# Three extra expert tiles in the edge loop where there were two

## What was changed

A third extra tile is computed inside the loop, and the second moves: the extra tiles now stand ahead of turn 0, behind turn 7 and behind turn 14. `FA` goes from 40 to 41, so `route` has 8 tiles instead of 9, and of those 2 kept ones instead of 3. Each engine's loop over turns is cut at these places, and the counts that it waits for are raised by one tile per cut. VectorE has one more turn written out beside its loops.

```diff
-EXTRA = (0, 9)
+EXTRA = (0, 7, 14)
+NX_TILES = len(EXTRA)
 FA = LOOPED + len(EXTRA)
...
 # ScalarE (TensorE has the same)
-                with act.Fori(0, EXTRA[1]) as i:
-                    body(i, NE)
-                extra(1)
-                with act.Fori(EXTRA[1], FI - 1) as i:
-                    body(i, 2 * NE)
-                body(FI - 1, 2 * NE, last=True)
+                turns = EXTRA + (FI - 1,)
+                for x in range(NX_TILES):
+                    if x:
+                        extra(x)
+                    with act.Fori(turns[x], turns[x + 1]) as i:
+                        body(i, (x + 1) * NE)
+                body(FI - 1, NX_TILES * NE, last=True)
...
 # VectorE
-                with dve.Fori(1, EXTRA[1]) as i:
-                    body(i, NE)
-                extra(1)
-                body(EXTRA[1], 2 * NE, fresh=True)
-                with dve.Fori(EXTRA[1] + 1, KI) as i:
-                    body(i, 2 * NE)
-                body(KI, 2 * NE, keep=1)
+                turns = EXTRA + (KI,)
+                for x in range(NX_TILES):
+                    if x:
+                        extra(x)
+                        body(turns[x], (x + 1) * NE, fresh=True)
+                    if turns[x] + 1 < turns[x + 1]:
+                        with dve.Fori(turns[x] + 1, turns[x + 1]) as i:
+                            body(i, (x + 1) * NE)
+                body(KI, NX_TILES * NE, keep=1)
```

More of the change, by code:

```diff
@@ L148 @@
 LOOPED = STEPS * EP // NE
-EXTRA = (0, 9)
+EXTRA = (0, 7, 14)
+NX_TILES = len(EXTRA)
+assert EXTRA[0] == 0 and EXTRA[-1] * SETS * EP < 120
 FA = LOOPED + len(EXTRA)
@@ L1834, in _ @@
                 sp.sem_inc(S["yfree"], NE)
-                for lo, hi, before in ((0, EXTRA[1] * PER_LOOP, NE), (EXTRA[1] * PER_LOOP, NOUT, 2 * NE)):
-                    with sp.Fori(lo, hi) as i:
+                turns = EXTRA + (NOUT // PER_LOOP,)
+                for x in range(NX_TILES):
+                    before = (x + 1) * NE
+                    with sp.Fori(turns[x] * PER_LOOP, turns[x + 1] * PER_LOOP) as i:
                         for e in range(NE):
@@ L2056, in _ @@
                 KI = NOUT // PER_LOOP
-                with dve.Fori(1, EXTRA[1]) as i:
-                    body(i, NE)
-                extra(1)
-                body(EXTRA[1], 2 * NE, fresh=True)
-                with dve.Fori(EXTRA[1] + 1, KI) as i:
-                    body(i, 2 * NE)
-                body(KI, 2 * NE, keep=1)
+                turns = EXTRA + (KI,)
+                for x in range(NX_TILES):
+                    if x:
[5 more added lines that the diff above has]
+                body(KI, NX_TILES * NE, keep=1)
                 with dve.Fori(KI + 1, FI - 1) as i:
-                    body(i, 2 * NE, keep=2)
-                body(FI - 1, 2 * NE, last=True, keep=2)
+                    body(i, NX_TILES * NE, keep=2)
+                body(FI - 1, NX_TILES * NE, last=True, keep=2)
                 evacuate(STEPS - 1, SETS - 1)
                 for p in range(EP):
-                    output((STEPS - 1) * EP + p, ((SETS - 1) * EP + p) % NE, 2 * NE, LOOPED - 1)
+                    output((STEPS - 1) * EP + p, ((SETS - 1) * EP + p) % NE, NX_TILES * NE, LOOPED - 1)
                 left = dve.value_load(ed["left_i"][0:1, 0:1], min_val=0, max_val=1)
@@ L2183, in _ @@
                 step_destinations(0, 0, 0)
[L2184 to L2189, removed]
+                turns = EXTRA + (FI - 1,)
+                for x in range(NX_TILES):
+                    if x:
+                        extra(x)
+                    with pe.Fori(turns[x], turns[x + 1]) as i:
+                        body(i, (x + 1) * NE)
+                body(FI - 1, NX_TILES * NE, last=True)
                 for p in range(EP):
-                    down((STEPS - 1) * EP + p + 2 * NE, ((SETS - 1) * EP + p) % NE)
+                    down((STEPS - 1) * EP + p + NX_TILES * NE, ((SETS - 1) * EP + p) % NE)
                 left = pe.value_load(ed["left_i"][0:1, 0:1], min_val=0, max_val=1)
```

## The program it belongs to

```python
# M nodes, 4 experts, the 2 best of each node; agg comes from 131072 edges and one loop per node
ee = exp(e - e_max[dst]); denom = segment_sum(ee, dst)
agg = segment_sum(h[src] * (ee / denom[dst])[:, :, None], dst) + b_gat
scores = layernorm(agg, ln_gamma, ln_beta).reshape(M, HEADS, NUM_EXPERTS).mean(1)
topk_s, topk_i = top_k(scores, 2); w = softmax(topk_s)
for ei in range(NUM_EXPERTS):
    g = where(topk_i == ei, w, 0.0).sum(-1)
    out = out + g[..., None] * (gelu(x @ W1[ei] + b1[ei]) @ W2[ei] + b2[ei])
```

## Baseline

| | before |
|---|---|
| time, median of 3 runs | 2527.4 us (2527.25 to 2528.63) |
| profiled execution, its own time | 2529.14 us |
| its span in the trace | 2527.2 us |
| TensorE busy | 2126.1 us (84%) |
| VectorE busy | 1477.3 us (58%) |
| ScalarE busy | 1198.3 us (47%) |
| GpSimd busy | 1627.2 us (64%) |
| first and last gather of the edge loop | 1599.6 and 2359.1 us |

### Profiler output for the unedited kernel

How to read it: one execution, slowest core, us unless ns; L and a number is a source line. 1 busy time by engine, 2 the same in 40 slices (tenths; PEclk the granted TensorE clock), 3 DMA queues, 4 the chain that set the end, 5 groups by cost and what they waited for, 6 DMA issues and landing times. The chain is left out here.

```text
span 2527.2 us, 51348 instructions
## 1 busy us (share of the span) xinstructions
PE 2126.1 (84%) x16664; PEld 1973.4 (78%) x16664; DVE 1477.3 (58%) x4180; ACT 1198.3 (47%) x2838; POOL 1627.2 (64%) x1661
## 2 busy tenths in 40 slices
PE   6768888888799699999766679598888998888988
PEld 5657787888788599999766668587777887777878
DVE  8867756655454466666673236455555465455596
ACT  6333334444443633333333325366656676666462
POOL 7167777766665277777777730577777777777250
PEclk9999889999999899999878778799999999999999
DMA  3143344445444566665633343222122122211345
GB/s 114 59 125 99 99 154 156 152 145 185 151 137 147 181 181 189 189 190 176 206 96 105 103 118 110 16 39 36 34 37 36 31 41 36 34 18 10 107 157 195
DMA packets 181711, 277.66 MB, mean 110 GB/s; under 512 B 67654, under 2 KB 135684, under 8 KB 180388
## 3 DMA queue, kind: packets, MB, share of 16 engines
q0 software_dynamic: 67088, 138.05, 21.0%
q1 hardware_dynamic: 86280, 130.11, 15.9%
q10 hardware_dynamic: 28172, 7.34, 1.4%
HBM read 204.27 MB, written 71.11 MB: 109 GB/s over the span
## 5 line engine op out<-in xcount | busy, mean ns | idle before, releaser
L1854 POOL DMA_INDIRECT nrow<-node_tab,eidx x608 | 575.4, 946 | 203.4 <-issue 183.5
L781 PE MATMUL ps_agg<-oh,msg 128*128 128x128 f32 x3840 | 552.1, 305 | 154.3 <-DMA msg<-table,src_i 149.2
L781 PEld LDWEIGHTS ps_agg<-oh,msg 128*128 128x128 f32 x3840 | 526.4, 218 | 185.6 <-issue 145.6
L889 POOL DMA_INDIRECT msg<-table,src_i x488 | 481.4, 986 | 190.8 <-issue 142.0
L1187 POOL DMA_INDIRECT msg<-table,src_i x472 | 468.9, 994 | 205.2 <-issue 139.5
L2155 PE MATMUL ps_ey<-big,ehid 128*128 128x256 f32 x1280 | 309.6, 385 | 77.6 <-DVE y_keep L2017 77.6
L856 ACT ACTIVATE oh<-iota,nrel 128x128 f32<-128x128 f32 x488 | 156.1, 391 | 402.7 <-PE ps_agg L781 395.6
L2147 PE MATMUL ps_eh<-agg,big 128*128 (+1 forms) x2560 | 324.3, 281 | 24.4 <-PEq L2105 22.4
L2147 PEld LDWEIGHTS ps_eh<-agg,big 128*128 128x128 f32 x2560 | 309.3, 194 | 36.0 <-PEq L2105 22.5
L1159 ACT ACTIVATE oh<-iota,nrel 128x128 f32<-128x128 f32 x472 | 150.7, 390 | 372.6 <-PE ps_agg L781 366.1
L2155 PEld LDWEIGHTS ps_ey<-big,ehid 128*128 128x128 f32 x1280 | 231.1, 190 | 113.9 <-DVE y_keep L2017 81.3
(11 more groups left out here) (301 smaller groups left out, 3259.6 us busy)
## 6 DMA issues: line engine op xcount, KB each, us to landing
a_tab<-big SPq DMA_DIRECT2D x9, 3136.0 KB, 11.4
big<-a_tab SPq DMA_DIRECT2D x63, 448.0 KB, 3.7
msg<-table,src_i POOLq DMA_INDIRECT x960, 2.9
yx_dram<-y_keep SPq DMA_DIRECT2D x120, 128.0 KB
table<-x_sb SPq DMA_DIRECT2D x14, 896.0 KB, 4.1
agg<-yx_dram SPq DMA_DIRECT2D x11, 1024.0 KB, 7.1
nrow<-node_tab,eidx POOLq DMA_INDIRECT x608
x_sb<-in_x ACTq DMA_DIRECT2D x2, 3072.0 KB
```

Source lines behind the costliest of these rows:

```text
L781: last = t_.matmul(ps[:, h * WIN:(h + 1) * WIN], msg[:, t, h * P:(h + 1) * P], oh[:, t, :], start=(t == 0), stop=(t == GT - 1), skip_group ...
L889: nc.gpsimd.indirect_dma_start(msg[s][:, t, :], None, g["table1"], bass.IndirectOffsetOnAxis(ap=g["src_i"][:, at:at + 1], axis=0)).then_in ...
L1854: nc.gpsimd.indirect_dma_start(nrow[s][:, t, :], None, node_tab, bass.IndirectOffsetOnAxis(ap=idx[s][:, t:t + 1], axis=0)).then_inc(done, 16)
```

## A guess before measuring

GpSimd's gathers were to bound the loop, which absorbs the tile for nothing, and TensorE the end of `route`, with VectorE close behind: 2527.4 - 14.1 = 2513.3 us, between 2510.5 and 2518.5.

## Timing with the edit

Run time stayed within half a per cent, down by 0.43%.

| | before | after |
|---|---|---|
| time, median | 2527.4 us (5 runs, 2526.43 to 2529.53) | 2516.22 us (5 runs, 2515.22 to 2520.52) |
| ratio after / before, 95% interval | | 0.9957 (0.9943 to 0.9972) |
| profiled execution, its own time / its span | 2529.14 / 2527.2 us | 2515.22 / 2513.4 us |
| first gather of the edge loop to `route`'s first VectorE operation | 780.24 us | 780.22 us |
| `route`, from the start of VectorE's first operation to the end of its last | 142.92 us | 131.02 us |

The kernel became faster by 11.2 us of median time; by the interval of the ratio, by 7.1 to 14.4 us. The two stretches in the last two lines of the table come from the first and last rows of the timelines: the loop takes one tile more in the same time, `route` is 11.90 us shorter.

A forecast was written before the change was run, and what follows sets the result against it.

The forecast's parts named there:

- the loop absorbs the tile: Edge loop: GpSimd's gathers set steps of 9.99 us, catch-up steps take 8.43, so the third tile is charged nothing.
- TensorE sets the end: End of `route`: VectorE waits for TensorE, so four passes fewer save 14.06 us, nearly all of it off the time.
- two limits: End of `route`: TensorE's limit 2508.7 us, with VectorE's close behind at 2508.3.
- The strongest way to the other side: Edge loop and `route`: gathers run dry, tile paid in full (+14.1 us), ending at 2532.5; chance of slower 0.04.
- Its other half: In `route`: VectorE holds the saving to about 9 us.

## Looking back

### Why the forecast of 2513.3 us was right, and which term was off

**The main cause.** The kernel became faster because the last stage (`route`) has one expert tile less, while the edge loop takes that tile in at no price that the runs show. The last stage's part of the trace went from 142.92 to 131.02 us, 11.90 us less; the loop's stayed at 780.2 us. Behind the point where TensorE last waits for VectorE the stage is 14.05 us shorter, TensorE's four passes; ahead of that point it is 2.15 us longer. With the last stage alone shortened and the loop left as it was, the kernel took 2516.98 us, 12.0 us less than before on the same chip; with the third tile in the loop alone, it took 2530.2 us beside 2528.96, a ratio of 1.0004 (0.9994 to 1.0013, that is 1.5 us less to 3.3 us more).

**That the loop absorbs the tile: right.** The forecast said that the gathers pace the loop at 1.25 us each, ten us a step, that TensorE needs 8.4 us a step when it has work to catch up, and that nine steps make up for a block of 14.06 us. After the change the block behind turn 14 took 14.05 us, the steps behind it 8.4 us, and VectorE waited for gathered rows again 100 us later, with about 70 us of the loop left. Once the loop ran, GpSimd never waited over 0.3 us for its indices, in any of eight traces with two or three extra tiles; so no insertion held up the gathers.

**That TensorE sets the end: right, but its sum left out a term.** The forecast took two limits for the end of the last stage side by side: TensorE's, the end before less four passes (2522.75 - 14.06 = 2508.7), and VectorE's, with four second operations of 0.48 us added and four outputs taken off (2508.3). It let the later one decide and took off nearly all of 14.06 us. The two come one after the other. Up to 87 us into the last stage VectorE sets the pace and TensorE waits for its outputs; then VectorE speeds up, and TensorE runs through to the end. What VectorE does more ahead of that handover is therefore paid on top of TensorE's time. Four passes whose outputs had taken one VectorE operation (0.33 us from start to start) became passes with two (0.87 us): 4 x 0.54 = 2.16 us, and 14.06 - 2.16 = 11.90 us. The forecast had these operations and put them into the wrong limit; with them in the sum, at the 0.54 us measured, it would have said 2515.5 us, against 2516.2 measured. With the second operation and its wait left out for four passes, the last stage took 128.55 us instead of 131.02, all of it gained ahead of the point where TensorE takes over: the 2.16 us were back, and 0.3 us more.

**Why VectorE paces the first part.** There GpSimd adds up the kept tiles, and VectorE's combining operations (weight a stored output and add it on), which read two tensors in SBUF, take 0.83 us on average; with GpSimd's additions left out of the changed kernel they take 0.48 us, TensorE no longer waits for VectorE, and the last stage falls from 131.02 to 118.66 us. The DMA engines were busier then, so their traffic is not what slows VectorE. VectorE's bias operation, which reads one operand in PSUM and one in SBUF, takes 0.41 us with the additions and 0.42 us without. The Trainium skill's page "SBUF — State Buffer", section "Who interferes with whom", states that a VectorE instruction with two SBUF inputs contends with a GpSimd instruction that reads SBUF, and that one with at most one SBUF input, outside the 2-port perf modes, does not contend with GpSimd; the trace agrees, with 0.83 against 0.48 us for the first and 0.41 against 0.42 us for the second.

**The strongest way to the other side did not occur.** It wanted the gathers to run dry behind three insertions and to add 14.1 us to the loop; the longest wait for indices was 0.3 us. Its other half, VectorE holding the saving of the last stage to about 9 us, pointed the right way: it held it to 11.90 us.

**What stays open.** Of the 11.2 us between the medians, how much is the 11.9 of the last stage and how much is noise can't be told below some us: the interval is 7.1 to 14.4 us, and the loop alone varied by 3 us from trace to trace with the same number of extra tiles. The forecast saving of 14.1 us lies inside that interval too, so the times alone do not show the missing term; the length of the last stage does. The test of the same tile without GpSimd's additions did not come out as expected: nine tiles took 135.88 us and eight 118.66, a difference of 17.22 us where 14.06 was wanted. The 3.2 us more lie in stretches at a lower granted clock of TensorE; each of the two kernels ran once, on different chips.

### What to carry to other kernels

Work can be moved for nothing into a loop that another engine paces, if the engine that takes it catches up before the next block or the end, and if the pacing engine has enough staged work to go on meanwhile; both can be read beforehand, from the period of a normal step, the period of a step that catches up, and the steps that are left. When two engines pace a stage one after the other, their costs add: find the point of the handover in the timeline, and charge what either does more ahead of it or behind it, instead of taking the larger of two totals. An experiment that is to take an operation away must take its wait away too: with the wait kept, the four passes without their second operation gave back 0.66 us, and without it 2.47 us.

### What the runs showed of the hardware that had not been expected

GpSimd's 39 small additions, 38.7 us of its busy time, cost VectorE 23.4 us: its 120 combining operations summed to 73.8 us with them and to 50.4 us without. The profile shows this loss as longer busy time of VectorE's operations and not as a wait: 0.83 us each instead of 0.48 where the additions run, with no idle time before them.

TensorE's granted clock fell for some us inside the last stage in some runs. In the kernel with nine tiles there and without GpSimd's additions it was 0.66 from 2390 to 2400 us, and 0.50, which is the level of 1.2 GHz, from 2392 to 2396 us. The 32 `up` matmuls of the stage's first two passes took 6.46 us there, against 3.84 us in the changed kernel, where the clock was 1.00. Ahead of them lay 1.19 us without work and 32 matmuls of 60 rows, but the same idle time and the same matmuls lie ahead of them in the changed kernel, so why the clock fell in one and not in the other stays open.
